# Softmax attention: six first projections in two banks, the bias product among the first units, part of the weight split on VectorE

## The chip, the cores and the metric

The kernel runs on one core of a Trainium2 chip. The metric is the device time of one execution in microseconds (us), the median of several runs. TensorE multiplies matrices into the banks of PSUM; VectorE, ScalarE and GpSimd do the element-wise work, each with its own in-order queue; semaphores order the engines against each other.

## The reference

A two-layer decoder on 32 sequences of 128 tokens with 128 features. Six blocks run one after the other, each with a residual sum and a layer norm behind it: gated recurrence, linear attention, top-1 experts, state space, softmax attention, top-8 experts. The change touches the fifth alone, which computes this (16 heads of 64, a context of 120 rows for each sequence, cut to the core):

```python
q = (query_sequence @ Wq + bq).reshape(b, tq, H, DQ)
kv = key_value_sequence @ Wkv + bkv
k = kv[..., :H * DK].reshape(b, tkv, H, DK)
v = kv[..., H * DK:].reshape(b, tkv, H, DV)
scores = jnp.einsum('bqhd,bkhd->bhqk', q, k) / jnp.sqrt(jnp.float32(DK))
scores = jnp.where(key_value_padding_mask[:, None, None, :], neg_inf, scores)
scores = jnp.where(causal[None, None, :, :], scores, neg_inf)
attn = jax.nn.softmax(scores, axis=-1)
out = jnp.einsum('bhqk,bkhd->bqhd', attn, v).reshape(b, tq, H * DV)
return out @ Wo + bo
```

The value bias is not added to v. Since the attention weights of a row sum to one, it adds the same row to every output, bv @ Wo + bo, which the kernel computes once ("the bias product").

## The kernel before

Every block is written as five instruction streams, one for each engine, with the order written out by hand and a semaphore for every hand-over. A block begins when all engines have left the block before it. All weights of the softmax block are in SBUF long before it begins.

**Split products.** The projections are computed in three matmuls each: every operand is split into a high part (rounded by ScalarE's copy into the matmul's type, lines L1772 and L1775 for the weights, L1731 and L1733 for the turned X and context) and a low part (the rest, a subtraction: GpSimd's L1707 for the weights, VectorE's L1926 and L1928 for X and context). `product` (matmuls at L1815) adds high times high, high times low and low times high. The three weight slices of 128x1024 are queries, keys and values.

**Groups and units.** The 32 sequences are eight groups of four. A group's X and context are turned on TensorE (`turn_xc`, L1807 and L1809) into one bank, `v_bank`, emptied by ScalarE (`xc_out`) and VectorE (`xc_lower`). For each group there are 16 query and key projections (`qk_project`; even ones are queries, odd ones keys, each a chunk of 128 features), in two halves of eight heads. They all go into one bank, `qk_bank`, which ScalarE empties with the bias added (`qk_out`, L1741 and L1743) before the next may begin. The first six of the first half (numbers 0 to 5) are run ahead of the loop over units, numbers 6 and 7 in unit -4.

A unit is one sequence and one half of the heads; there are 64. In unit u each engine works at several units at once: TensorE transposes probabilities of u (`turn`, L1861), runs the projections two at a time, the output product of u-1 (L1886), the scores of u+3 (L1851), the values of u (L1873) and the value projection of u+4. VectorE adds the mask for u+3 (`masked`, L1938), takes the maximum (`tops`, L1943) and for u+2 the sum (`sums`, L1949). GpSimd subtracts the maximum for u+3 (L1674) and scales u+2 (L1678). ScalarE takes the exponential of u+2 (L1755). So the first scores are in unit -3, and the first transposes of probabilities in unit 0.

**The start.** ScalarE scales the query bias (L1770), rounds the query and key weights, empties the two turned tiles and rounds the value weights. VectorE spreads the value bias over 128 columns into the first two chunks of the still unused query tile (L1976, `bv_wide`). TensorE turns X and then the context in the same bank, runs the bias product (16 matmuls, L1895) into `out_bank`, and the six projections; VectorE adds the output bias to the product (L1980). GpSimd makes the causal mask, the low parts of all three weight slices and the mask of the first group (L1683, L1685).

Of the kernel before, what the change touches and what calls it, by code (L numbers as in the profile page):

```python
# [22 lines left out]
P = 128  # L23
# [4 lines left out]
GB = 4  # L28
# [1590 lines left out]
def softmax_attention(nc, X, ctx, w, ident, eps, loaded, n_loads):  # L1619

    with ExitStack() as stack:
# [19 lines left out]
        vare, rstd = m.sb("vare", [P, GB]), m.sb("rstd", [P, GB])  # L1641
        bv_wide = qT[:, 0:2, :].rearrange("p c (k t) -> p (c k) t", t=P)

        consts_ready, mask_ready, x_plus, bias_ready = m.sem("consts_ready"), m.sem("mask_ready"), m.sem("x_plus"), m.sem("bias_ready")
        w_rounded, w_ready, xc_turned, xc_high, xc_ready = m.sem("w_rounded"), m.sem("w_ready"), m.sem("xc_turned"), m.sem("xc_high"), m.sem("xc_ready")
# [19 lines left out]
        def seqs_of(g):  # L1665
            return X[:, g * GB:(g + 1) * GB, :]

        @block.gpsimd
        def _(pool):
# [53 lines left out]
        def _(act):  # L1723
            def xc_out(n):
                g, c = divmod(n, 2)
                act.wait_ge(xc_turned, n + 1)
                if g >= 2:
                    act.wait_ge(qk_product, 2 * CHUNKS5 * (g - 1))
                    act.wait_ge(v_product, PER * (g - 1))
                if c == 0:  # L1730
                    act.activation(xT[0][g % 2][:], v_bank[:], ACT.Copy).then_inc(xc_high, 1)  # L1731
                else:
                    act.activation(cT[0][g % 2][:], v_bank[:, 0:NC], ACT.Copy).then_inc(xc_high, 1)  # L1733

            def qk_out(h, i):
                c, k = HALF * (h % 2) + i // 2, i % 2
                act.wait_ge(qk_product, 2 * HALF * h + i + 1)
                if h >= 2:
                    act.wait_ge(scores_ready, 2 * GB * (h - 1))
                if k == 0:  # L1740
                    last = act.activation(qT[:, c, :], qk_bank[:], ACT.Identity, bias=bq[:, c:c + 1], scale=scale)  # L1741
                else:
                    last = act.activation(kT[:, c, :], qk_bank[:, 0:NC], ACT.Identity, bias=w["bk"][:, c:c + 1])  # L1743
                last.then_inc(qk_ready, 1)
# [53 lines left out]
        def _(pe):  # L1798
            def turn_xc(n):
                g, c = divmod(n, 2)  # L1800
                if n:
                    pe.wait_ge(xc_ready, n)
                if g:
                    pe.wait_ge(v_ready, PER * (g - 1) + 4 + c)
                for s in range(GB):
                    if c == 0:
                        last = pe.transpose(v_bank[:, s * T:(s + 1) * T], X[:, g * GB + s, :], ident[:])  # L1807
                    else:
                        last = pe.transpose(v_bank[:, s * S2:(s + 1) * S2], ctx[:, g * GB + s, :], ident[0:S2, 0:S2])  # L1809
                last.then_inc(xc_turned, 1)  # L1810
# [10 lines left out]
            def qk_project(h, i):  # L1821
                c, k, g = HALF * (h % 2) + i // 2, i % 2, h // 2
                n = 2 * HALF * h + i
                if n:
                    pe.wait_ge(qk_ready, n)
                pe.wait_ge(w_ready, k + 1)
                pe.wait_ge(xc_ready, 2 * g + 2)
                if k == 0:
                    last = product(qk_bank[:], of_weight(0, c * P, (c + 1) * P), [t[g % 2][:] for t in xT])
                else:  # L1830
                    last = product(qk_bank[:, 0:NC], of_weight(1, c * P, (c + 1) * P), [t[g % 2][:] for t in cT])
                last.then_inc(qk_product, 1)

            def v_project(n):
                g, s, side = n // PER, n % GB, (n // GB) % 2
                if n:
                    pe.wait_ge(v_ready, n)
                pe.wait_ge(w_ready, SLICES)
                pe.wait_ge(xc_ready, xc_before(n - 4))
# [79 lines left out]
        def _(dve):  # L1919
            seq = Steps(dve, dve_steps, 0)  # L1920

            def xc_lower(n):
                g, c = divmod(n, 2)
                dve.wait_ge(xc_high, n + 1)
                if c == 0:
                    dve.tensor_tensor(xT[1][g % 2][:], v_bank[:], xT[0][g % 2][:], ALU.subtract).then_inc(xc_ready, 1)  # L1926
                else:
                    dve.tensor_tensor(cT[1][g % 2][:], v_bank[:, 0:NC], cT[0][g % 2][:], ALU.subtract).then_inc(xc_ready, 1)  # L1928

            def masked(u):  # L1930
# [3 lines left out]
                if u >= 4:  # L1934
                    dve.wait_ge(p_turned, u - 3)
                else:
                    dve.wait_ge(w_ready, SLICES)
                dve.tensor_tensor(prob[u % 4].rearrange("p (a h) k -> p a h k", a=2), score_bank[:, :, 0:NC].rearrange("p a (h k) -> p a h k", k=S2),  # L1938
# [36 lines left out]
            dve.wait_ge(loaded["L1_xattn"], 16 * n_loads["L1_xattn"])  # L1975
            dve.tensor_copy(bv_wide, over_last(w["bv"][:], P)).then_inc(consts_ready, 1)  # L1976
            xc_lower(0)
            xc_lower(1)
            dve.wait_ge(bias_ready, 1)
            dve.tensor_tensor(out_b[:], out_bank[:, 0:D], w["bo"][:], ALU.add).then_inc(bias_ready, 1)  # L1980
            for u in range(-4, UNITS + 4):
# [7 lines left out]
                if 0 <= u + 3 < UNITS:  # L1989
                    masked(u + 3)  # L1990
                    tops(u + 3)
                if 0 <= u + 2 < UNITS:
                    sums(u + 2)
                if k == 0 and g >= 1:
                    residual(g - 1)


# [585 lines left out]
```

## Time and profile before

| | us |
|---|---|
| median of 3 runs (lowest to highest) | 1457.36 (1455.9 to 1459.4) |
| profiled execution, its own time | 1455.36 |
| profiled execution, span from first to last instruction | 1453.2 |
| first instruction of the softmax block | 652.9 |
| first instruction of the block after it | 1119.1 |

Busy shares of the span: TensorE 83%, its weight loads 69%, VectorE 62%, ScalarE 59%, GpSimd 50%. The mean granted clock of TensorE is 0.891 of full speed.

The profile is one execution seen by the hardware profiler. A stretch is named by microseconds from the first instruction. Matmuls are pipelined, so the duration of one is longer than the spacing of two, and their ends are modelled. A row in order of time names the engine (PE is TensorE, PEld its weight loads, DVE VectorE, ACT ScalarE, POOL GpSimd), the line, the tiles written and read, the number of instructions merged into it and, in brackets, how long the engine had been idle and what ended that. The granted clock is 1.00 at 2.4 GHz and 0.50 at 1.2 GHz.

### The profile page before, as it was taken

How to read it: one execution, taken by the hardware profiler on the slowest of the kernel's cores; microseconds unless marked ns; L12 is line 12 of the kernel's file. 1: busy time of each engine (PE TensorE's matmuls, PEld its weight loads, DVE VectorE, ACT ScalarE, POOL GpSimd, SP SyncE). 2: the span in 40 equal slices, each digit the busy share in tenths (PEclk: the TensorE clock that was granted, in tenths of full speed). 3: DMA queues.
4: the chain of work that ended last, by engine and by line, in shares of the span. 5: the costliest groups of instructions: out<-in, count | busy, mean ns of one | idle time of the engine just before them, and what ended most of it. 6: DMA issues, size and time to landing. Idle time of an engine off the chain costs nothing. (4 is left out here: it accounts for less than half of the span.)

```text
span 1453.2 us, 23741 instructions
## 1 busy us (share of the span) xinstructions
PE 1210.5 (83%) x7924; PEld 996.3 (69%) x7924; DVE 906.7 (62%) x2071; ACT 861.4 (59%) x1688; POOL 728.0 (50%) x698
## 2 busy tenths in 40 slices
PE   3774898573992588867999999999997899999997
PEld 1333798573992466655778778778786788888885
DVE  3773599571543469862556656666664587777665
ACT  2674998511760468754666666666664555555554
POOL 4431778462007101123557557557564576767665
PEclk9897899755995599986999999999998699999999
DMA  8603940011212400000000000000000244443431
GB/s 149 205 0 112 291 132 2 1 41 55 63 29 63 104 1 1 1 1 0 2 1 1 2 1 2 1 1 1 2 2 1 69 123 128 124 127 124 128 123 58
DMA packets 103834, 82.53 MB, mean 57 GB/s; under 512 B 17273, under 2 KB 82723, under 8 KB 103587
## 3 DMA queue, kind: packets, MB, share of 16 engines
q1 hardware_dynamic: 99458, 76.35, 18.6%
q0 software_dynamic: 2048, 4.20, 1.0%
q8 instruction: 66, 1.08, 0.3%
q10 hardware_dynamic: 2208, 0.47, 0.2%
q14 instruction: 54, 0.43, 0.1%
HBM read 54.38 MB, written 26.61 MB: 56 GB/s over the span
## 5 line engine op out<-in xcount | busy, mean ns | idle before, releaser
L2179 POOL TENSOR_TENSOR t_hidden_part<-t_hidden,t_hidden_part 128x512 fp32r<-128x512 f32 x136 | 175.7, 1293 | 92.9 <-ACT t_hidden_part L2229 92.3
L2249 ACT ACTIVATE t_act_gate<-t_bank 128x512 f32<-128x512 f32 x136 | 81.0, 596 | 99.7 <-PE t_bank L2299 99.7
L2486 DVE TENSOR_TENSOR t_bank<-t_act_gate,t_bank 128x512 f32<-128x512 f32 x128 | 88.9, 694 | 65.5 <-PE t_bank L2299 34.6
L2299 PE MATMUL t_bank<-t_xT_high,t_wT_high 128*128 128x512 f32 x272 | 108.6, 399 | 0.4
L2299 PE MATMUL t_bank<-t_xT_low,t_wT_high 128*128 128x512 f32 x272 | 106.9, 393 | 0.0
L2299 PE MATMUL t_bank<-t_xT_high,t_wT_low 128*128 128x512 f32 x272 | 106.4, 391 | 0.0
L1674 POOL TENSOR_TENSOR L_xattn_Wkv<-L_xattn_Wkv,sa_top 128x960 f32<-128x960 f32 x32 | 57.3, 1791 | 67.8 <-DVE sa_top L1943 67.8
L2493 DVE TENSOR_TENSOR t_hidden<-t_bank,t_combine 128x512 f32<-128x512 f32 x128 | 88.4, 691 | 4.1
L2229 ACT ACTIVATE t_hidden_part<-t_hidden 128x512 fp32r<-128x512 f32 x136 | 84.9, 624 | 7.9 <-DVE t_hidden L2493 7.4
L1743 ACT ACTIVATE sa_kT<-sa_bank,L_xattn_bk 128x480 f32<-128x480 f32 x64 | 42.2, 660 | 75.0 <-PE sa_bank L1815 74.9
L2299 PE MATMUL t_bank<-t_hidden_part,t_wT_high 128*128 128x512 f32 x272 | 86.3, 399 | 0.3 <-POOL t_hidden_part L2179 0.3
L966 POOL DMA_INDIRECT t_x_in<-sorted_y,t_y_row x32 | 30.5, 953 | 110.4 <-DMA sorted_y<-t_y_out 101.0
L1851 PE MATMUL sa_wide<-sa_kT,sa_qT 64*128 64x120 f32 x1024 | 78.4, 296 | 0.0
L1761 ACT ACTIVATE sa_probT<-sa_wide 120x1024 f32<-120x1024 f32 x64 | 65.6, 1026 | 20.0 <-PE sa_wide L1861 20.0
L1938 DVE TENSOR_TENSOR L_xattn_Wkv<-sa_wide,sa_mask 128x960 f32<-128x960 f32 x32 | 37.0, 1155 | 62.0 <-PE sa_wide L1851 62.0
L1886 PEld LDWEIGHTS sa_bank<-L_xattn_Wo,sa_attT 128*128 128x128 f32 x512 | 70.5, 202 | 6.9 <-issue 1.0
L1886 PE MATMUL sa_bank<-L_xattn_Wo,sa_attT 128*128 128x128 f32 x512 | 72.0, 287 | 1.5 <-DVE X L1956 0.8
L1851 PEld LDWEIGHTS sa_wide<-sa_kT,sa_qT 64*128 64x128 f32 x1024 | 66.3, 199 | 9.5 <-issue 2.9
L1674 POOL TENSOR_TENSOR L_xattn_Wq<-L_xattn_Wq,sa_top 128x960 f32<-128x960 f32 x16 | 28.6, 1791 | 87.0 <-DVE sa_top L1943 87.0
L1873 PE MATMUL sa_bank<-sa_probT,sa_v 120*64 120x128 f32 x1024 | 70.0, 279 | 0.4 <-ACT sa_probT L1761 0.4
L1873 PEld LDWEIGHTS sa_bank<-sa_probT,sa_v 120*64 120x64 f32 x1024 | 54.6, 136 | 20.6 <-issue 19.3
L1509 DVE SCALAR_TENSOR_TENSOR ss_conv<-ss_raw,L_attn_conv_w,ss_conv 128x512 f32<-128x512 f32 x72 | 53.9, 750 | 21.8 <-ACT ss_conv L1382 20.1
(419 smaller groups left out, 3528.5 us busy)
## 6 DMA issues: line engine op xcount, KB each, us to landing
t_combine<-weights_of SPq DMA_DIRECT2D x256, 128.0 KB, 2.9
sorted_x<-X SPq DMA_DIRECT2D x1, 18880.0 KB, 69.4
t_x_in<-sorted_x SPq DMA_DIRECT2D x39, 64.0 KB, 1.8
sorted_y<-t_y_out SPq DMA_DIRECT2D x3, 768.0 KB, 4.1
X<-in_x SPq DMA_DIRECT2D x4, 512.0 KB, 8.1
L_ffn_fc<-in_L_ffn_expert_fc SPq DMA_DIRECT2D x1, 2048.0 KB
L_ffn_proj<-in_L_ffn_expert_proj SPq DMA_DIRECT2D x1, 2048.0 KB
out<-X SPq DMA_DIRECT2D x8, 256.0 KB, 3.1
```

What stands on the lines that cost most here:

```text
L1509: last = dve.scalar_tensor_tensor(conv[c][:], raw[c][:, :, k:k + T], w["conv_w"][:, c, k:k + 1], conv[c][:], ALU.mult, ALU.add)
L1674: pool.tensor_tensor(prob[u % 4], prob[u % 4], over_last(top[u % 4][:], S2), ALU.subtract).then_inc(below_ready, 1)
L1761: act.activation(probT[:], turn_bank[0:S2].rearrange("p a (h t) -> p (a h) t", t=T), ACT.Copy).then_inc(probT_ready, 1)
L1851: last = pe.matmul(score_bank[:, odd, h * S2:(h + 1) * S2], qT[r, c, s * T:(s + 1) * T], kT[r, c, s * S2:(s + 1) * S2], start=True, stop=True)
L1873: last = pe.matmul(pv_bank[DEPTH5 * odd:DEPTH5 * (odd + 1), h * T:(h + 1) * T], v[:, s, at:at + DEPTH5], probT[:, HALF * odd + h, :], star ...
L1886: last = pe.matmul(out_bank[:, s * D:(s + 1) * D], attT[:, h, :], w["Wo"][:, HALF * side + h, :], start=(u % PER == 0 and h == 0), stop=(u ...
L2179: pool.tensor_tensor(parts[1][u % (LAG1 + 1)][:], hidden[u % 4][:], parts[0][u % (LAG1 + 1)][:], ALU.subtract).then_inc(hidden_ready, 1)
L2229: act.activation(parts[0][u % (LAG1 + 1)][:], hidden[u % 4][:], ACT.Copy).then_inc(high_ready, 1)
L2249: act.activation(act_gate[u % 2][:], gate_bank[u % 2][:], ACT.Silu).then_inc(act_ready, 1)
L2299: done = pe.matmul(dst[:], weights[k], moving[l], start=(first and n == 0), stop=(last and n == 2))
L2486: dve.tensor_tensor(dst[:], act_gate[u % 2][:], up_bank[u % 2][:], ALU.mult).then_inc(product_ready, 1)
L2493: dve.tensor_tensor(hidden[u % 4][:], up_bank[u % 2][:], combine[n % AHEAD1][:], ALU.mult).then_inc(weighed, 1)
```

## The change

- The tile of the turned context of group 0 goes to `turn_bank` instead of `v_bank`, and its transposes no longer wait for the first tile to be emptied (`turned_in`).
- Projections 1, 3 and 5 go to `pv_bank` instead of `qk_bank` (`qk_in`). Projections 2 to 6 wait for the copy out of the one but the one before, 7 and later for the one before.
- ScalarE's order at the start is: query weights, the two turned tiles, key weights, value weights, query bias. It then waits for all four of these and runs an exponential over one column (`warm`), ahead of which the table of the exponential is loaded.
- The low part of the key weights is computed by VectorE behind its subtractions; GpSimd keeps those of queries and values.
- The bias product moves from ahead of the projections to the beginning of unit -1, and the addition of the output bias to unit 0, between `tops` and `sums`. The spread value bias lies in the last two chunks of the query tile.

```diff
-        bv_wide = qT[:, 0:2, :].rearrange("p c (k t) -> p (c k) t", t=P)
+        warm = m.sb("warm", [P, 1])
+        bv_wide = qT[:, 6:8, :].rearrange("p c (k t) -> p (c k) t", t=P)
...
+        def turned_in(n):
+            return turn_bank[:, 0, :] if n == 1 else v_bank[:]
+
+        def qk_in(n):
+            return pv_bank if n in (1, 3, 5) else qk_bank
...
@@ pool
-            for k in range(SLICES):
+            for k in (0, 2):
                 pool.wait_ge(w_rounded, k + 1)
                 pool.tensor_tensor(w_low[:, k, :], raw[k], w_high[:, k, :], ALU.subtract).then_inc(w_ready, 1)
@@ act
-            act.activation(bq[:], w["bq"][:], ACT.Copy, scale=scale).then_inc(consts_ready, 1)
-            for k in range(2):
-                act.activation(w_high[:, k, :], raw[k], ACT.Copy).then_inc(w_rounded, 1)
+            act.activation(w_high[:, 0, :], raw[0], ACT.Copy).then_inc(w_rounded, 1)
             xc_out(0)
             xc_out(1)
-            act.activation(w_high[:, 2, :], raw[2], ACT.Copy).then_inc(w_rounded, 1)
-            act.wait_ge(bias_ready, 1)
-            act.wait_ge(consts_ready, 1)
+            for k in (1, 2):
+                act.activation(w_high[:, k, :], raw[k], ACT.Copy).then_inc(w_rounded, 1)
+            act.activation(bq[:], w["bq"][:], ACT.Copy, scale=scale).then_inc(w_rounded, 1)
+            act.wait_ge(w_rounded, SLICES + 1)
+            act.activation(warm[:], bq[:, 0:1], ACT.Exp, scale=0.0)
             for i in range(6):
                 qk_out(0, i)
@@ pe
-                if n:
+                if n >= 7:
                     pe.wait_ge(qk_ready, n)
-                pe.wait_ge(w_ready, k + 1)
+                elif n >= 2:
+                    pe.wait_ge(qk_ready, n - 1)
+                if k == 0:
+                    pe.wait_ge(w_ready, 1)
+                else:
+                    pe.wait_ge(early_ready, 2)
                 pe.wait_ge(xc_ready, 2 * g + 2)
...
             turn_xc(0)
             turn_xc(1)
-            pe.wait_ge(consts_ready, 2)
-            for c in range(CHUNKS5):
-                last = pe.matmul(out_bank[:, 0:D], bv_wide[:, c, :], w["Wo"][:, c, :], start=(c == 0), stop=(c == CHUNKS5 - 1))
-            last.then_inc(bias_ready, 1)
             for i in range(6):
                 qk_project(0, i)
             for u in range(-4, UNITS + 1):
+                if u == -1:
+                    pe.wait_ge(early_ready, 1)
+                    for c in range(CHUNKS5):
+                        last = pe.matmul(out_bank[:, 0:D], bv_wide[:, c, :], w["Wo"][:, c, :], start=(c == 0), stop=(c == CHUNKS5 - 1))
+                    last.then_inc(bias_ready, 1)
@@ dve
-            dve.tensor_copy(bv_wide, over_last(w["bv"][:], P)).then_inc(consts_ready, 1)
+            dve.tensor_copy(bv_wide, over_last(w["bv"][:], P)).then_inc(early_ready, 1)
             xc_lower(0)
             xc_lower(1)
-            dve.wait_ge(bias_ready, 1)
-            dve.tensor_tensor(out_b[:], out_bank[:, 0:D], w["bo"][:], ALU.add).then_inc(bias_ready, 1)
+            dve.wait_ge(w_rounded, 2)
+            dve.tensor_tensor(w_low[:, 1, :], raw[1], w_high[:, 1, :], ALU.subtract).then_inc(early_ready, 1)
...
+                if u == 0:
+                    dve.wait_ge(bias_ready, 1)
+                    dve.tensor_tensor(out_b[:], out_bank[:, 0:D], w["bo"][:], ALU.add).then_inc(bias_ready, 1)
                 if 0 <= u + 2 < UNITS:
                     sums(u + 2)
```

## Rows read from the trace of the kernel before

**Rows 1.** Stretches: length, then busy us (instructions) by engine, TensorE's clock, DMA share, GB/s.

```profile
652.90:660.42 7.52, 5.23 (x24) 4.86 (x25) 2.10 (x3) 4.10 (x6) 6.87 (x6) 0.50 0.01 2
660.42:673.47 13.05, 8.39 (x21) 4.31 (x20) 0.29 (x1) 4.04 (x6) 3.55 (x3) 0.63 0.00 1
673.47:679.95 6.48, 5.70 (x12) 3.56 (x13) 0.00 (x0) 1.94 (x3) 0.00 (x0) 0.50 0.00 0
679.95:691.55 11.60, 10.54 (x73) 7.67 (x72) 7.26 (x8) 8.25 (x11) 5.33 (x3) 0.94 0.00 0
691.55:1115.00 423.45, 405.69 (x3603) 335.25 (x3602) 263.65 (x356) 273.79 (x380) 257.86 (x161) 0.98 0.01 1
```

**Rows 2.** Waits from 652 to 720: waited for, us in total, times, longest.

```profile
DVE L_xattn_Wq L1938 <- PE sa_wide L1851: 25.4, 2, 20.8
```

**Rows 3.** In order of time, the start: start, duration, engine, line, operation.

```profile
652.91 0.21 ACT L1770 ACTIVATE sa_bq<-L_xattn_bq 128x8 f32<-128x8 f32 x1 [0.28 <-PEq L1251]
...
652.93 1.09 PE L1807 MATMUL sa_bank<-ident,X 128*128 128x128 f32 x4 [6.49 <-PEq L1251]
653.03 1.04 ACT L1772 ACTIVATE sa_w_high<-L_xattn_Wq 128x1024 fp32r<-128x1024 f32 x1
...
654.25 2.35 POOL L1707 TENSOR_TENSOR sa_w_low<-L_xattn_Wq,sa_w_high 128x1024 fp32r<-128x1024 f32 x1 [0.43 <-ACT sa_w_high L1772]
654.92 0.57 ACT L1731 ACTIVATE sa_xT<-sa_bank 128x512 fp32r<-128x512 f32 x1
655.53 0.69 DVE L1926 TENSOR_TENSOR sa_xT<-sa_bank,sa_xT 128x512 fp32r<-128x512 f32 x1 [1.85 <-ACT sa_xT L1731]
...
657.13 3.64 PE L1895 MATMUL sa_bank<-L_xattn_Wo,sa_qT 128*128 128x128 f32 x16
...
660.42 0.96 PE L1815 MATMUL sa_bank<-sa_xT,sa_w_high 128*128 128x512 f32 x2
```

**Rows 4.** In order of time, projections 4 and 5, then the first value projection.

```profile
668.72 1.22 PE L1815 MATMUL sa_bank<-sa_xT,sa_w_high 128*128 128x512 f32 x2 [0.75 <-ACT sa_kT L1743]
...
671.14 1.17 PE L1815 MATMUL sa_bank<-sa_cT,sa_w_high 128*128 128x480 f32 x2 [0.78 <-ACT sa_qT L1741]
...
677.26 0.63 PE L1815 MATMUL sa_bank<-sa_w_high,sa_cT 128*120 128x512 f32 x1
...
677.69 0.63 PE L1815 MATMUL sa_bank<-sa_w_low,sa_cT 128*120 128x512 f32 x1
```

**Rows 5.** In order of time, the first units.

```profile
681.88 1.16 DVE L1938 TENSOR_TENSOR L_xattn_Wq<-sa_wide,sa_mask 128x960 f32<-128x960 f32 x1 [20.79 <-PE sa_wide L1851]
...
683.41 0.73 PE L1815 MATMUL sa_bank<-sa_xT,sa_w_high 128*128 128x512 f32 x2
...
684.31 1.16 PE L1851 MATMUL sa_wide<-sa_kT,sa_qT 64*128 64x120 f32 x16
...
684.41 0.69 ACT L1741 ACTIVATE sa_qT<-sa_bank,sa_bq 128x512 f32<-128x512 f32 x1 [0.42 <-PE sa_bank L1815]
685.12 1.28 ACT L1755 ACT_TABLE_LOAD   x1
...
688.02 0.73 PE L1815 MATMUL sa_bank<-sa_xT,sa_w_high 128*128 128x512 f32 x2 [1.01 <-ACT sa_kT L1743]
...
691.55 1.09 PE L1861 MATMUL sa_wide<-ident,L_xattn_Wq 128*120 128x128 f32 x8
```

**Rows 6.** A line of another block: count, duration ns least/median/most, first and last start.

```profile
L821 DVE TENSOR_TENSOR la_spread<-la_att,la_own_run x24: 1224/1852/2303, 164.5 to 263.6; 128x1024 f32<-128x1024 f32 x24
```

**Rows 7.** Stretch around the first scores, columns as in rows 1.

```profile
679.00:682.00 3.00, 3.00 (x20) 2.24 (x19) 0.12 (x1) 1.06 (x2) 0.00 (x0) 0.59 0.00 0
```

**Rows 8.** In order of time, one output product at the full clock.

```profile
709.50 1.05 PE L1886 MATMUL sa_bank<-L_xattn_Wo,sa_attT 128*128 128x128 f32 x8
```

**Rows 9.** Stretches around the turned contexts of groups 2 and 6, columns as in rows 1.

```profile
750.00:760.00 10.00, 8.15 (x57) 6.69 (x57) 5.96 (x14) 4.92 (x7) 3.54 (x2) 0.83 0.00 1
...
970.00:980.00 10.00, 8.15 (x78) 6.56 (x76) 7.02 (x16) 5.61 (x9) 3.54 (x2) 1.00 0.00 0
```

More of the change, by code:

```diff
@@ L1730, in xc_out @@
                 if c == 0:
-                    act.activation(xT[0][g % 2][:], v_bank[:], ACT.Copy).then_inc(xc_high, 1)
+                    act.activation(xT[0][g % 2][:], turned_in(n), ACT.Copy).then_inc(xc_high, 1)
                 else:
-                    act.activation(cT[0][g % 2][:], v_bank[:, 0:NC], ACT.Copy).then_inc(xc_high, 1)
+                    act.activation(cT[0][g % 2][:], turned_in(n)[:, 0:NC], ACT.Copy).then_inc(xc_high, 1)
             def qk_out(h, i):
@@ L1740, in qk_out @@
                 if k == 0:
-                    last = act.activation(qT[:, c, :], qk_bank[:], ACT.Identity, bias=bq[:, c:c + 1], scale=scale)
+                    last = act.activation(qT[:, c, :], qk_in(2 * HALF * h + i)[:], ACT.Identity, bias=bq[:, c:c + 1], scale=scale)
                 else:
-                    last = act.activation(kT[:, c, :], qk_bank[:, 0:NC], ACT.Identity, bias=w["bk"][:, c:c + 1])
+                    last = act.activation(kT[:, c, :], qk_in(2 * HALF * h + i)[:, 0:NC], ACT.Identity, bias=w["bk"][:, c:c + 1])
                 last.then_inc(qk_ready, 1)
@@ L1800, in turn_xc @@
                 g, c = divmod(n, 2)
-                if n:
+                if n >= 2:
                     pe.wait_ge(xc_ready, n)
@@ L1806, in turn_xc @@
                     if c == 0:
-                        last = pe.transpose(v_bank[:, s * T:(s + 1) * T], X[:, g * GB + s, :], ident[:])
+                        last = pe.transpose(turned_in(n)[:, s * T:(s + 1) * T], X[:, g * GB + s, :], ident[:])
                     else:
-                        last = pe.transpose(v_bank[:, s * S2:(s + 1) * S2], ctx[:, g * GB + s, :], ident[0:S2, 0:S2])
+                        last = pe.transpose(turned_in(n)[:, s * S2:(s + 1) * S2], ctx[:, g * GB + s, :], ident[0:S2, 0:S2])
                 last.then_inc(xc_turned, 1)
@@ L1823, in qk_project @@
                 n = 2 * HALF * h + i
-                if n:
+                if n >= 7:
                     pe.wait_ge(qk_ready, n)
-                pe.wait_ge(w_ready, k + 1)
+                elif n >= 2:
[4 more added lines that the diff above has]
+                    pe.wait_ge(early_ready, 2)
                 pe.wait_ge(xc_ready, 2 * g + 2)
                 if k == 0:
-                    last = product(qk_bank[:], of_weight(0, c * P, (c + 1) * P), [t[g % 2][:] for t in xT])
+                    last = product(qk_in(n)[:], of_weight(0, c * P, (c + 1) * P), [t[g % 2][:] for t in xT])
                 else:
-                    last = product(qk_bank[:, 0:NC], of_weight(1, c * P, (c + 1) * P), [t[g % 2][:] for t in cT])
+                    last = product(qk_in(n)[:, 0:NC], of_weight(1, c * P, (c + 1) * P), [t[g % 2][:] for t in cT])
                 last.then_inc(qk_product, 1)
@@ L1837, in v_project @@
                     pe.wait_ge(v_ready, n)
-                pe.wait_ge(w_ready, SLICES)
+                pe.wait_ge(w_ready, 2)
                 pe.wait_ge(xc_ready, xc_before(n - 4))
@@ L1925, in xc_lower @@
                 if c == 0:
-                    dve.tensor_tensor(xT[1][g % 2][:], v_bank[:], xT[0][g % 2][:], ALU.subtract).then_inc(xc_ready, 1)
+                    dve.tensor_tensor(xT[1][g % 2][:], turned_in(n), xT[0][g % 2][:], ALU.subtract).then_inc(xc_ready, 1)
                 else:
-                    dve.tensor_tensor(cT[1][g % 2][:], v_bank[:, 0:NC], cT[0][g % 2][:], ALU.subtract).then_inc(xc_ready, 1)
+                    dve.tensor_tensor(cT[1][g % 2][:], turned_in(n)[:, 0:NC], cT[0][g % 2][:], ALU.subtract).then_inc(xc_ready, 1)
             def masked(u):
@@ L1936, in masked @@
                 else:
-                    dve.wait_ge(w_ready, SLICES)
+                    dve.wait_ge(w_ready, 2)
+                    dve.wait_ge(early_ready, 2)
                 dve.tensor_tensor(prob[u % 4].rearrange("p (a h) k -> p a h k", a=2), score_bank[:, :, 0:NC].rearrange("p a (h k) -> p a h k", k=S2),
@@ L1995, in _ @@
                     residual(g - 1)
+E1, WIDTH1 = 32, 64
+CLUSTERS, MEMBERS = 8, 4
+OPEN = 4
+TOPK, SCALE1 = 8, 2.5
+PAIRS1 = E1 * WIDTH1 // P
+UNITS1 = PAIRS1 + 1
+CHUNK1 = 2 * GB
+AHEAD1, FIRST1, LAG1 = 6, 8, 4
+TAKEN = -2e30
 E1, WIDTH1 = 32, 64
```

2 lines of the change are left out of this document (1 added, 1 removed).

## The prediction

> **What bounds the kernel now.** The first view to read is the page's share of busy time, in the table above: TensorE is busy for 83% of the span, more than any other engine. That is a mean over six blocks that run one after the other, so it says nothing of the stretch that the edits touch. The second view is therefore the same busy times in five stretches of the softmax block [rows 1]. From 691.55 us to its end TensorE is busy for 405.69 of 423.45 us at a granted clock of 0.98. There the block is bound by TensorE, and only less work on it, or less waiting, would shorten it. In the 38.65 us ahead of that, nobody is bound by throughput: TensorE is busy for 8.39 us of 13.05 in the second stretch, and its clock is at the lower of its two levels (1.2 GHz) for most of the time, 0.63 in that stretch and 0.50 in the next. The waits say who suffers: VectorE sits 20.8 us until the first scores come [rows 2]. No other work of the kernel runs meanwhile, so each microsecond taken off the way to the first scores moves all that follows.
>
> The third view is the order of time in that way. It has three legs. (a) From the start at 652.9 to the first projection at 660.42 [rows 3]: TensorE turns X, waits for ScalarE and VectorE to empty the one bank, turns the context, then runs the bias product, sixteen matmuls in 3.64 us, and only then the first projection. (b) Projections 0 to 5 in one bank, 660.42 to 673.47 [rows 1, 4]: a matmul triple, ScalarE's copy out, the next triple, so neither engine overlaps the other; from 668.72 to 671.14 one such step takes 2.42 us [rows 4]. (c) Projections 6, 7 and 8, the first value projection and the scores, 673.47 to the first mask addition at 681.88, 8.41 us, again at the lower clock [rows 1, 5].
>
> **The change, leg by leg.** All sums are made against the profiled execution: 1455.36 us, with a span of 1453.2; the median of the runs is 1457.36, 2.0 us above it, and I add that at the end.
>
> (a) *Start.* ScalarE begins with the high part of the query weights at 652.91, without the eight bias columns (0.21) before it. It takes 1.04 us [rows 3], so it is done at 653.95, and GpSimd's low part follows 0.18 us behind, as it does now (654.07 to 654.25), for 2.35 us: ready at 656.48. Meanwhile the eight transposes go into two banks without a wait. Four take 1.09 us, eight about 2.0: done at 654.95. ScalarE's copies (0.57 each) end at 654.63 and 655.53, VectorE's subtractions (0.69) at 655.36 and 656.25. So the last thing that the first projection waits for is GpSimd, and it starts at 656.55 in place of 660.42: **3.9 us gained**. The bias product that stood there goes into leg (d).
>
> (b) *Six projections in two banks.* Projection 0 runs at the lower clock: a triple issues one matmul each 0.43 us (677.26 to 677.69), 1.28 in all, and its copy out could start 1.65 us after its start (the step of 2.42 less a copy of 0.69 and two hand-overs of 0.04) [rows 4, 5]. Projection 1 needs the key weights' low part, now on VectorE. ScalarE rounds these weights after its two copies, 655.5 to 656.55, and the wait for that stands ahead of VectorE's subtraction; behind it on VectorE is only the first mask addition, which has nothing to do for 13 us. The trace of before has no such subtraction on VectorE; the nearest row is a product of two 128x1024 tiles in SBUF, 1.22 us at the least, 1.85 in the median and 2.30 at the most [rows 6]. I take the least, since GpSimd is between its two subtractions (656.48 to 657.6) for most of that time: ready at 657.85, the moment at which projection 0 has been issued anyway. The most, 2.30, would delay projection 1 by 1.1 us and, as what follows shows, the whole by 0.5.
>
> The Trainium skill (SBUF — State Buffer, Who interferes with whom) states that a VectorE instruction with both inputs in SBUF contends with a GpSimd instruction that reads SBUF. By that rule the subtraction would be nearer its middle row, as GpSimd's value weights begin 0.3 us before it ends; the sum would then lose some 0.2 us, and the rows' spread of 1.22 to 2.30 us [rows 6] is of a kind with it.
>
> Next ScalarE: value weights (1.04) to 657.5, the bias columns to 657.65, then the new wait for all four and a tiny exponential, ahead of which its table is loaded: 1.28 us, the load that stands at 685.12 now [rows 5]. I give the exponential itself 0.2, as the eight columns take. So the first copy out starts at 659.15 though projection 0 was ready at 658.2; queued behind are all copies out. Copy 0 ends at 659.85 and projection 2 starts there; copy 1 ends at 660.5. From here the pace is the slower of TensorE's issue and a bank's round. At the lower clock issue is 1.28 us a projection; at the full one a round (1.00 from 683.41 to the copy, the copy's 0.69, and two hand-overs of 0.04) takes 1.77 us for two projections, 0.88 each [rows 5]. Four steps lead to projection 6: 3.5 us if the clock is up, 5.1 if not. Today the clock comes up twice. Once it is close behind 660.42 (0.50 till then, 0.63 on the mean of the next stretch), some 3.3 us after the dense stream of the bias product began at 657.13 [rows 1, 3]. The other time it is near 681.5 (0.59 on the mean of 679 to 682, so 0.5 us of three at the full level), 4.2 us after the first value projection, which closed up behind projection 7 at 677.26 [rows 4, 7]. A stream from 656.55, with a hole of 0.3 us ahead of projection 2, would thus get it between 660 and 663, its hole counted. I take 4.5: projection 6 at 664.35. The leg is 7.8 us in place of 13.05: **5.2 gained**.
>
> (c) *Projections 6 to 8.* These stay in one bank, but at the full clock. Round of 6: 1.77; of 7: 1.71, with the value projection under it; then 0.90 to the scores (683.41 to 684.31), their 1.16 and a hand-over of 0.04 to the mask addition [rows 5]. That is 5.6 us in place of 8.41: **2.8 gained**; at the lower clock nothing. Mask addition at 669.95 in place of 681.88. The other inputs are there: GpSimd's value weights by 660 and its mask, three steps later, by 663.
>
> (d) *The bias product comes back* at unit -1, ahead of projection 12. Eight such matmuls take 1.05 us at the full clock [rows 8], sixteen 2.1. TensorE idles 1.01 us at that very place today, until 688.02, for ScalarE's copy behind an exponential [rows 5]. So 2.1 less 1.0: **1.1 lost**. The bounds are 0 (all hidden) and 2.6 (3.64 at the lower clock less 1.0). The loss stays, because the transposes of unit 0 begin at 691.55 with no slack on TensorE. Its wait for VectorE's copy is void (done by 653.7). The copy lands in the last quarter of the query tile, which is first written by ScalarE behind that same projection. The addition of the output bias (0.3 us at the size of a small operation) goes to unit 0 on VectorE, with the third unit's sum behind it; that sum leads to GpSimd's scaling, which is queued behind GpSimd's own subtraction, so I cost it at nothing, and at 0.3 if that cover is gone. The table load taken out of unit -2 gives back 0.27 us on ScalarE, which lies under the bias product now: nothing.
>
> Sum: -3.9 - 5.2 - 2.8 + 1.1 = **-10.8 us**. The profiled execution would take 1444.6, the median 1446.5. The mechanism that remains is the mean clock of the long stretch, which the shift in time may alter by one or two falls: a fall costs 17% of 10 us, 1.7 us, and it comes behind some of the waits for the turned context and not behind others [rows 9].
>
> **Rivals.** *The lower clock holds through the projections.* In the one-bank chain TensorE was busy for 5.70 of 6.48 us and the clock stayed at 0.50 [rows 1]; alternating banks also leave holes, above all the 0.8 us between projections 6 and 7. Against it: from 685 on, with holes of a microsecond, the full clock held (0.94 over that stretch [rows 1]). Then projection 6 starts at 664.95 and 8.41 us follow as now: mask addition at 673.4, 8.5 gained, 1.1 lost: -7.4, a median of 1450.0. The Trainium skill (TensorE: Matmul & The Clock Gate, A second HAM failure mode: psum-queue depth-cycling) says that cycling through banks leaves TensorE short idles often enough that its clock goes up and down. By that rule this rival would be the forecast.
>
> *More than that.* The bias product hides wholly and the clock is up by 660: -3.9 - 5.8 - 2.8 = -12.5, or with one fall less in the long stretch -14.2: 1443.2 to 1444.9.
>
> *It does not matter.* Another engine would have to set the first scores, such as GpSimd's weights. Ready by 660, they are 6 us early: near zero would need that plus the bias at full price. 1457.4.
>
> *Slower.* The shifted phase makes the clock fall behind all seven waits for the turned context, and stay low for twice as long. Rows 9 give the price: 1.7 a fall today, in five of the seven groups; 14 prices less 5 is +15.3, which less 10.8 is +4.5: 1461.9. It decides from 8.1 prices more than now. For it speaks that the falls do vary; against it, that no fall in this stretch has lasted that long.
>
> **How the numbers follow.** Forecast 0.62, lower clock 0.20, more 0.10, no effect 0.04, slower 0.04. A run of this kernel tells a change from none at about 0.2%, 2.9 us. The first three lie beyond that: faster 0.92, same 0.04, slower 0.04. The forecast alone spans, with the bias at 0 to 2.6, the clock's rise at 660 to 663 and a fall more or fewer, though not all at one end, 1443.5 to 1449.5. The range that leaves out 2 in 10 reaches to the lower-clock case and to most of the larger one: 1442.5 to 1451.5.
>
> **What would show it.** First projection near 656.5; VectorE's 128x1024 subtraction near 1.2 us; the table load before the first copy out, which starts near 659.1; projections 1, 3 and 5 no longer waiting for the copy just before; granted clock near 1.0 from some 661 on; mask addition near 670; sixteen bias matmuls of about 2.1 us near 675 to 677; transposes of unit 0 near 680.7. Wrong it would be if the clock column stays at 0.5 beyond 664, if the first copy is held beyond 660, or if later groups lose what the start has gained.

## The result and the profile after

| | before | after |
|---|---|---|
| median of 4 runs, us | 1456.63 (1455.5 to 1459.4) | 1442.85 (1439.89 to 1444.41) |
| ratio, 95% interval | | 0.9899 (0.9882 to 0.9915) |
| profiled execution, us | 1455.36 | 1442.3 |
| span, us | 1453.2 | 1440.2 |

The kernel is faster by 13.8 us on the medians, by 13.1 in the profiled executions. (The ratio is an estimate over the runs and not the quotient of the two medians, which is 0.9905, inside the interval.) The forecast was 10.8: the direction was right and so was the mechanism of the start, legs (a) to (c), but two terms of the sum failed, the cost of the bias product and the nothing set down for the long stretch, and the size came out too small. By the median the time lies just inside the lower end of the stated range, 1442.5, by the ratio (0.9899 of 1456.63 is 1441.9) just outside it. The block itself goes from 466.25 us (652.9 to the next block's first instruction) to 452.45; what is ahead of it and behind it varies by itself, as the last experiments show.

The same five stretches as in [rows 1], cut at the same events: start, first projection, projection 6, first scores on TensorE, transposes of unit 0, statistics of the last group. Columns as there.

```profile
653.40:657.05 3.65, 1.89 (x8) 1.54 (x8) 2.25 (x4) 3.35 (x5) 3.11 (x4) 0.50 0.00 0
657.05:664.23 7.18, 6.78 (x18) 4.41 (x19) 1.08 (x1) 5.57 (x10) 5.11 (x3) 0.68 0.01 2
664.23:668.56 4.33, 3.50 (x12) 2.00 (x12) 0.00 (x0) 2.52 (x4) 0.00 (x0) 1.00 0.00 0
668.56:679.85 11.29, 11.24 (x90) 8.98 (x89) 7.16 (x8) 6.75 (x10) 5.33 (x3) 1.00 0.01 2
679.85:1101.80 421.95, 404.19 (x3603) 333.78 (x3601) 263.93 (x357) 273.93 (x380) 257.86 (x161) 0.98 0.01 1
```

The lengths fall from 7.52 to 3.65, 13.05 to 7.18 and 6.48 to 4.33; the fourth falls by 0.31 and the long one by 1.5 at the same 0.98. Before, TensorE was busy for 8.39 us of 13.05 in the second stretch, now for 6.78 of 7.18, and the third runs at 1.00 where it ran at 0.50.

The start after, in order of time (columns as in [rows 3]):

```profile
654.64 2.36 POOL L1714 TENSOR_TENSOR sa_w_low<-L_xattn_Wq,sa_w_high 128x1024 fp32r<-128x1024 f32 x1 [0.33 <-ACT sa_w_high L1777]
...
656.90 1.23 DVE L1994 TENSOR_TENSOR sa_w_low<-L_xattn_Wkv,sa_w_high 128x1024 fp32r<-128x1024 f32 x1 [0.29 <-ACT sa_w_high L1781]
...
657.05 1.22 PE L1822 MATMUL sa_bank<-sa_xT,sa_w_high 128*128 128x512 f32 x2 [1.74 <-POOL sa_w_low L1714]
...
657.89 2.46 POOL L1714 TENSOR_TENSOR sa_w_low<-L_xattn_Wkv,sa_w_high 128x1024 fp32r<-128x1024 f32 x1 [0.89 <-ACT sa_w_high L1781]
657.93 1.28 ACT L1784 ACT_TABLE_LOAD   x1
...
659.33 0.67 ACT L1748 ACTIVATE sa_qT<-sa_bank,sa_bq 128x512 f32<-128x512 f32 x1
...
660.05 1.22 PE L1822 MATMUL sa_bank<-sa_xT,sa_w_high 128*128 128x512 f32 x2 [0.15 <-ACT sa_qT L1748]
...
662.48 0.74 PE L1822 MATMUL sa_bank<-sa_xT,sa_w_high 128*128 128x512 f32 x2
...
664.23 0.74 PE L1822 MATMUL sa_bank<-sa_xT,sa_w_high 128*128 128x512 f32 x2
...
669.79 1.16 DVE L1952 TENSOR_TENSOR L_xattn_Wq<-sa_wide,sa_mask 128x960 f32<-128x960 f32 x1 [11.67 <-PE sa_wide L1863]
```

The first projection is released by GpSimd's weights, as forecast. The pairs of matmuls show the clock: 1.22 us for two at 660.05, 0.74 at 662.48. VectorE's wait for the first scores is 11.67 us in place of 20.79 [rows 5]. The bias product in unit -1 and what follows:

```profile
674.51 0.40 PE L1822 MATMUL sa_bank<-sa_w_high,sa_cT 128*120 128x512 f32 x1
...
674.74 1.95 PE L1911 MATMUL sa_bank<-L_xattn_Wo,sa_qT 128*128 128x128 f32 x16
...
676.44 0.71 PE L1822 MATMUL sa_bank<-sa_xT,sa_w_high 128*128 128x512 f32 x2
...
679.85 1.04 PE L1873 MATMUL sa_wide<-ident,L_xattn_Wq 128*120 128x128 f32 x8
```

There is no hole on either side of it: the next projection starts at 676.44, when by its row the product is not yet at its end.

### The profile page after: what moved, and what is told of

It reads as the page before. It is cut to its first block and busy times, and to the rows that moved or that the text cites. A ratio compares the mean times of both kernels' runs of the same rounds, so it can differ in the third digit from the quotient of the medians.

```text
span 1440.2 us, 23745 instructions
## 1 busy us (share of the span) xinstructions
PE 1205.8 (84%) x7924; PEld 994.4 (69%) x7924; DVE 907.9 (63%) x2072; ACT 861.2 (60%) x1689; POOL 724.9 (50%) x697
## 5 line engine op out<-in xcount | busy, mean ns | idle before, releaser
L731 PE MATMUL la_bank<-L_xattn_dense_w,la_spread 128*128 128x128 f32 x512 | 62.4, 283 | 4.7 <-DVE la_res L794 4.7
```

Of the source, the lines that this page charges most:

```text
L731: last = pe.matmul(one_bank[:, at * D:(at + 1) * D], spread[(2 * g + part) % 4][:, s, e, :], w["dense_w"][:, e * D:(e + 1) * D], start=(e ...
```

## The experiments

All runs side by side. Times are from the block's first instruction, from the rows in order of time: the first projection on TensorE, the first mask addition on VectorE, ScalarE's copy of the first transposes ("unit 0"). "Rest" goes from there to the next block's first instruction. A group's length is from that copy of one group's first unit to the next group's; it is 53.6 us without and 55.15 with a fall of the clock, a short stretch at 0.50 (52.7 and 54.2 in group 0). "Falls" names the groups, 0 to 6, that have the longer one. The last group, 7, has a fall too in most runs; from its first copy to the next block it takes 44.5 us with one and 43.5 without, as in bias_first, first_and_eight, holes_filled and best.

Where the falls come is the same in all runs of the table but its last two, which have none. In each of groups 0 to 6, with a fall or without, TensorE waits 1.85 us for VectorE's subtraction on the next group's turned context, and in group 7 once about 2.06 us for GpSimd. Each fall begins within 1.4 us of the end of such a wait. Group 1 of the changed kernel, the wait and an output product at the lower clock (1.05 us at the full one [rows 8]):

```profile
742.78 0.70 PE L1822 MATMUL sa_bank<-sa_xT,sa_w_high 128*128 128x512 f32 x2 [1.85 <-DVE sa_cT L1941]
...
743.57 1.91 PE L1898 MATMUL sa_bank<-L_xattn_Wo,sa_attT 128*128 128x128 f32 x8
```

| run | first projection | first mask | unit 0 | rest | falls | block | median, us | ratio to before (95%) |
|---|---|---|---|---|---|---|---|---|
| before | 7.52 | 28.98 | 39.78 | 426.47 | 0 1 3 4 6 | 466.25 | 1456.63 | |
| before_1 | 7.54 | 29.04 | 39.83 | 426.52 | 0 1 3 4 6 | 466.35 | 1456.24 (one run) | |
| before_2 | 7.55 | 28.96 | 39.76 | 426.49 | 0 1 3 4 6 | 466.25 | 1457.78 (one run) | |
| after | 3.65 | 16.39 | 27.52 | 424.93 | 1 2 4 5 | 452.45 | 1442.85 | 0.9899 (0.9882 to 0.9915) |
| again | 3.67 | 16.28 | 27.44 | 425.01 | 1 2 4 6 | 452.45 | 1442.40 | 0.9897 (0.9884 to 0.9911) |
| after_3 | 3.62 | 16.15 | 27.31 | 425.04 | 1 3 4 6 | 452.35 | 1446.81 (one run) | |
| one_bank | 3.69 | 26.34 | 37.50 | 424.95 | 1 2 4 5 | 462.45 | 1453.23 | 0.9964 (0.9952 to 0.9976) |
| one_bank_filled | 3.71 | 21.73 | 32.89 | 426.56 | 0 1 2 4 5 | 459.45 | 1448.77 | 0.9942 (0.9927 to 0.9958) |
| banks_alone | 7.55 | 18.61 | 29.41 | 426.44 | 0 1 2 4 5 | 455.85 | 1447.67 | 0.9935 (0.9921 to 0.9949) |
| bias_first | 4.89 | 15.73 | 26.51 | 425.44 | 0 1 3 4 6 | 451.95 | 1443.71 | 0.9902 (0.9886 to 0.9919) |
| keys_on_gpsimd | 3.63 | 17.59 | 28.75 | 423.40 | 2 4 5 | 452.15 | 1442.64 | 0.9896 (0.9881 to 0.9911) |
| late_1 | 4.57 | 16.56 | 27.73 | 425.02 | 1 3 4 6 | 452.75 | 1445.69 (one run) | |
| shorter | 3.68 | 14.51 | 25.67 | 426.48 | 0 1 2 4 5 | 452.15 | 1442.86 | 0.9897 (0.9882 to 0.9912) |
| first_and_eight | 4.86 | 14.37 | 25.18 | 423.97 | 2 3 5 6 | 449.15 | 1440.58 | 0.9881 (0.9866 to 0.9896) |
| holes_filled | 3.71 | 16.34 | 27.51 | 417.74 | none | 445.25 | 1435.72 | 0.9851 (0.9828 to 0.9874) |
| best | 4.86 | 14.31 | 25.10 | 417.65 | none | 442.75 | 1434.44 | 0.9842 (0.9823 to 0.9861) |

**The changed kernel once more** (no edit).

> The changed kernel once more. My theory: four legs at the start repeat within 0.2 us each (first projection 3.65 us after the block starts, projection 6 7.2 us later, first mask addition 5.6 us later, transposes of unit 0 leave TensorE 11.1 us later), and the rest of the block, 425.0 us in the first profile against 426.4 before, varies by steps of about 1.7 us with the number of clock falls, so it need not repeat. Rival: the missing fall behind the turned context of group 1 is an effect of the change; then that group keeps the full clock again and the rest is 425.0 within 0.3.

The start repeats within 0.2 us. What the rival named came out: the rest is 425.01 and group 0, where the turned context of group 1 is awaited, is free of a fall again. But the other falls are not the same ones: group 5 has lost its fall and group 6 has one. The question goes to the last runs.

**One bank again.**

```diff
-            return pv_bank if n in (1, 3, 5) else qk_bank
+            return qk_bank
...
-                if n >= 7:
+                if n:
                     pe.wait_ge(qk_ready, n)
-                elif n >= 2:
-                    pe.wait_ge(qk_ready, n - 1)
```

> The changed kernel with all projections in one bank again. My theory: two banks pay mostly because they keep TensorE dense enough for the clock to come up. In one bank the holes keep it at the lower level: about 2.37 us a projection, projection 6 some 7.7 us later than in the changed kernel and the next leg 2.85 us longer, so 10 us slower than the changed kernel, about 1453. Rival: only the overlap counts and the clock comes up anyway; then a step takes 1.75 us, and it is 4.6 us slower, about 1447.5.

10.0 us longer in the block, 1453.23, as expected. The stretches of this run, projections 0 to 5 first (columns as in [rows 1]):

```profile
659.70:672.80 13.10, 8.69 (x17) 4.70 (x18) 1.06 (x1) 5.60 (x9) 5.09 (x3) 0.50 0.00 1
672.80:676.70 3.90, 2.60 (x6) 1.11 (x4) 0.00 (x0) 1.17 (x2) 0.00 (x0) 0.50 0.00 0
```

With the bias product gone from its front, the one-bank chain never sees the full clock. A step, 665.01 to 667.43, takes 2.42 us, as in [rows 4].

**One bank, holes filled with matmuls whose result nobody reads.**

```diff
                 last.then_inc(qk_product, 1)
+                if n < 8:
+                    for _ in range(3):
+                        pe.matmul(turn_bank[:, 1, 0:NC], w_high[:, 0, 0:P], cT[0][0][:], start=True, stop=True)
```

> The changed kernel with all projections in one bank and three matmuls of no use behind each of the first eight, into a bank that nobody reads yet, so that TensorE has hardly a hole. It parts the clock from the overlap. My theory: the clock comes up 3.5 to 5 us after the first projection and stays; from then on a step takes 1.75 us in place of 2.37 and the leg from projection 6 to the first mask addition 5.6 in place of 8.4: mask addition near 21 us after the block's start, between 16.4 (two banks) and 26.3 (one bank). Rival: the clock has little to do with it and the overlap is all; then 25 or more.

The clock comes up and stays, though the chain is the same:

```profile
656.50:661.50 5.00, 4.85 (x12) 3.43 (x12) 1.07 (x1) 3.31 (x6) 3.99 (x3) 0.55 0.01 3
661.50:675.00 13.50, 12.86 (x63) 8.92 (x62) 0.47 (x1) 5.60 (x9) 1.13 (x1) 1.00 0.00 0
```

So of the 10.0 us between one bank and two (26.34 and 16.39 to the first mask), 4.6 are the clock (26.34 to 21.73), though TensorE does more work, and 5.3 the overlap. The added matmuls do not spoil the second figure: the next projection still starts when ScalarE's copy ends (663.52 and 663.57), and the clock rises 8.2 us after the block's start here as in the changed kernel.

**The banks alone**, on the kernel before: `qk_in` and its waits as in the change, nothing else.

> The kernel before with one part of the change alone: projections 1, 3 and 5 in the second bank. My theory: nothing at the start moves (first projection 7.5 us after the block's start), but the bias product in front has the clock up, so the six run at 0.88 us each and the clock stays up: projection 6 at 12.8, first mask addition at 18.4 in place of 29.0, and the block 10.5 us shorter before the falls of the long stretch are counted (1.5 us each); a time of 1446 to 1449. Rival: the reordered start carries as much as the banks; then this gains 6 us or less.

10.4 us off the block at the same number of falls. All other parts of the change together add 2.2 us at the first mask (18.61 to 16.39), 1.9 at unit 0 (29.41 to 27.52) and 1.5 in the rest, where one fall is missing.

**The bias product ahead of the projections again.**

```diff
             turn_xc(1)
+            pe.wait_ge(early_ready, 1)
+            for c in range(CHUNKS5):
+                last = pe.matmul(out_bank[:, 0:D], bv_wide[:, c, :], w["Wo"][:, c, :], start=(c == 0), stop=(c == CHUNKS5 - 1))
+            last.then_inc(bias_ready, 1)
             for i in range(6):
                 qk_project(0, i)
             for u in range(-4, UNITS + 1):
-                if u == -1:
...
```

> The changed kernel with the bias product ahead of the projections again (output bias still added in unit 0). My theory: the product, dense at the lower clock, starts the first projection 1.9 us later but brings the clock up by then, so that the six run at 0.88 us each from the first one on: projection 6 at the same time as in the changed kernel within 0.3 us, and unit -1 loses nothing, so 0 to 0.5 us faster than the changed kernel. Rival: moving the product out is worth what it took off the start; then it is 1.4 us slower or more.

The first projection is 1.24 us later (1.9 expected) and the first mask 0.66 earlier. The rows show why: the product runs while GpSimd's weights are awaited, and the clock is up when it ends.

```profile
657.25 3.39 PE L1907 MATMUL sa_bank<-L_xattn_Wo,sa_qT 128*128 128x128 f32 x16
...
660.39 0.71 PE L1822 MATMUL sa_bank<-sa_xT,sa_w_high 128*128 128x512 f32 x2
```

Two matmuls take 0.71 from the first projection on, against 1.22 in the changed kernel. Unit 0 comes 1.0 us earlier; the rest takes 0.5 of it back (a fall more, a last group shorter by 1.0), and the times cannot be told apart (0.9902 and 0.9899, intervals overlapping). Moving the product gained nothing.

**The key weights' rest on GpSimd again** (`for k in range(SLICES)` there, the line on VectorE gone).

> The changed kernel with the key weights' low part on GpSimd again. My theory: projection 1 waits for GpSimd until about 659.4 in place of 658.2 (block starting at 653.4), projections 2 and 3 start 0.65 us later, the clock comes up at the same time or little later, and the first mask addition is 0.7 to 1.3 us later. Rival: ScalarE's table load hides it all, as the first copy out starts at 659.3 anyway; then under 0.2 us.

1.2 us later at the first mask: the table load does not hide it. Projection 2 starts 0.7 us later (7.35 after the block's start, 6.66 in the changed kernel). The other 0.5 is the clock, and there I was wrong: it comes up near 665.2, 11.3 us after the block's start in place of 8.2.

```profile
661.22:665.00 3.78, 3.78 (x11) 2.80 (x10) 0.00 (x0) 2.01 (x3) 3.56 (x3) 0.50 0.01 2
```

The time is the same, as the profile of this run has three falls in place of four.

**The start shifted by one more copy on ScalarE.**

```diff
+            for _ in range(1):
+                act.activation(kT[:, 0:2, :].rearrange("p c t -> p (c t)"), raw[0][:, 0:2 * NC], ACT.Copy)
             act.activation(w_high[:, 0, :], raw[0], ACT.Copy).then_inc(w_rounded, 1)
```

> The changed kernel with one more copy of 0.9 us ahead on ScalarE, which does nothing but shift the start. My theory: first projection and first mask addition 0.9 us later, and in the long stretch each group is again either 53.6 or 55.15, with other groups taking the longer time. Rival: which groups fall is a property of the program; then the same ones as in the changed kernel (groups 1, 2, 4 and 5 counted from 0).

A miss of mine: the first projection starts 0.9 us later, the first mask only 0.2 to 0.4, by the three profiles of the changed kernel. Projection 2 then follows 2.64 us behind the first (3.0 in the changed kernel, where TensorE stands idle for a copy out), and the clock comes up at the same distance from the block's start. This run, whose block begins at 655.3, and then the changed kernel, whose block begins at 653.4, each in the microsecond in which the clock rises:

```profile
663.00:664.00 1.00, 1.00 (x5) 0.78 (x4) 0.00 (x0) 0.56 (x2) 0.92 (x2) 0.78 0.00 0
```

```profile
661.05:662.05 1.00, 1.00 (x5) 0.75 (x3) 0.00 (x0) 0.31 (x1) 0.92 (x2) 0.74 0.07 16
```

A mean of 0.78 puts the rise near 663.4, 8.1 us after the start; 0.74 puts it near 661.6, 8.2 after it. So the first projection's start alone did not set the first mask. The groups that fall are not those of the first profile, but their number is again four.

**Eight projections in two banks, and the value weights' rounding on VectorE** (so that ScalarE loads its table 1 us earlier).

```diff
-            return pv_bank if n in (1, 3, 5) else qk_bank
+            return pv_bank if n in (1, 3, 5, 7) else qk_bank
...
-            for k in (1, 2):
-                act.activation(w_high[:, k, :], raw[k], ACT.Copy).then_inc(w_rounded, 1)
+            act.activation(w_high[:, 1, :], raw[1], ACT.Copy).then_inc(w_rounded, 1)
...
+            dve.tensor_copy(w_high[:, 2, :], raw[2]).then_inc(early_ready, 1)
```

> The changed kernel with projection 7 in the second bank and the value weights' rounding on VectorE behind its subtraction, so that ScalarE loads its table 1 us earlier. My theory: the first copy out starts 5.3 us after the block's start (5.9 now), projection 2 follows 0.6 earlier, projection 7 does not wait: first mask addition near 15.1 (16.3 now). Rival: the clock's rise sets the pace of the six, not ScalarE; then only the 0.8 of projection 7 is gained, 15.5 to 15.7.

1.8 us earlier at the first mask, more than expected, and 0.3 off the block: group 0 has a fall again (54.2 us), and nothing of it is left in the time.

**Bias product first, and eight projections in two banks.**

> Bias product ahead of the projections again and projection 7 in the second bank too, the rest as in the changed kernel. My theory: the wait of projection 7 for the copy of 6 goes (0.8 us), and unit -1 loses nothing: transposes of unit 0 copied out 25.6 us after the block's start (27.5 in the changed kernel), so 1.5 to 2 us faster than the changed kernel at the same number of falls. Rival: projections 7 and 8 only wait elsewhere, for ScalarE; then at most 0.5 us better than with the bias product first alone (26.5).

Unit 0 at 25.18, 2.3 us earlier than in the changed kernel, with four falls in groups 0 to 6 and none in the last: 3.3 us off the block, of which 1.0 is the last group. 1440.58, a ratio of 0.9881.

**The long stretch's holes filled**, with matmuls into a bank that is free then and that nobody reads.

```diff
                     turn_xc(2 * (u // PER + 1) + u % PER)
+                    if u % PER == 1:
+                        pe.wait_ge(attT_ready, u)
+                        for _ in range(8):
+                            pe.matmul(pv_bank[:, 0:NC], w_high[:, 0, 0:P], cT[0][u // PER % 2][:], start=True, stop=True)
```

> The changed kernel with eight matmuls of no use in the hole of 1.85 us that TensorE has in each of groups 0 to 6 while it waits for the next group's turned context. My theory: the falls of the clock in the long stretch come from these holes and cost 1.56 us each (a group is 55.15 us with one and 53.59 without); with the holes filled none of the seven groups has one, each takes 53.6 or less, and the kernel is 6 to 7 us faster than the changed one with its four falls, about 1436. Rival: the falls come from elsewhere, or the added matmuls push the group back by as much; then 1442 or more.

All seven groups take 52.7 to 53.6 us and the clock is 1.00 over the whole stretch. The first row is this run, the second the changed kernel:

```profile
681.95:1094.00 412.05, 406.85 (x3645) 334.86 (x3644) 262.05 (x354) 273.42 (x378) 257.91 (x161) 1.00 0.01 1
```

```profile
679.85:1093.00 413.15, 397.35 (x3535) 327.92 (x3534) 262.97 (x354) 270.35 (x376) 254.83 (x159) 0.98 0.01 1
```

In group 1 the wait is now taken up by the added matmuls:

```profile
741.68 2.00 PE L1920 MATMUL sa_bank<-sa_cT,sa_w_high 128*128 128x480 f32 x8
```

7.2 us off the block (four falls at 1.56 and 1.0 in the last group), 0.9851. So the falls of groups 0 to 6 come of these waits. The last 1.0 is not of the filling itself: the 2.06 us of group 7 stay open in this run, and no fall follows them. **All of it together**, bias first, eight projections, holes filled:

> Bias product first, eight projections in two banks and the holes filled. My theory: the gains add up, 27.5 - 25.2 = 2.3 us at the start and the falls: about 1434. Rival: they share a cause and do not add; then no better than with the holes filled alone.

442.75 us in the block and 1434.44 us, the quickest version. The two gains add up in the block (2.5 us, 2.3 expected), while the medians differ by 1.3, within what their intervals allow.

**Three more profiles**, two of the kernel before and one of the changed one, unedited.

> The kernel before again, for its profile. The median fell by 14 to 15 us, the profiled block by 13.7, and only 12.2 of that at equal falls of the clock. My theory: the one profiled execution of before was among its quicker ones, and others have one or two falls more in the long stretch (groups of 55.15), so that 6 or 7 of its 7 groups fall. Rival: the long stretch keeps its five falls and the time lies in the blocks ahead of it (before 652.9), where the change has no part.

> As the run before it, a further execution of the kernel before: theory, six or more of seven groups with a fall where the time is above 1457; rival, five, and a later start of the block.

> A third profile of the changed kernel. Theory: three to five groups of seven with a fall, not always the same ones, the start the same within 0.2 us; rival: groups 1, 2, 4 and one more each time.

For the kernel before my theory is wrong and the rival right; for the changed one it is the other way round. The block of the kernel before takes 466.25 to 466.35 us in all three, always with five falls in the same groups (and one in the last), and the changed one 452.35 to 452.45, always with four, not always the same, group 0 free each time. What varies from run to run is outside: the block begins between 652.8 and 656.5 in these profiles, and what follows it takes 333.9 to 335.9. So the change is worth 13.9 us in the block, and the ratio, 14.7 us of 1456.6 with an interval of 12.4 to 17.2, agrees with it.

## Why the prediction was too small

- **(a) Start**: 3.9 forecast, 3.87 measured, released by GpSimd as forecast. But this term is not worth 3.9 us on its own: 0.9 us later cost 0.2 to 0.4 in late_1, and on top of the second bank the other parts, with the first projection 3.9 earlier, gave 2.2 at the first mask (banks_alone). As I read these runs, legs (a) and (b) share a limit, the moment when the clock comes up and ScalarE is ready; that the terms add up as forecast holds for the order in which they were taken.
- **(b) Six projections**: 5.2 forecast, 5.87 measured. Projection 2 came 3.0 us after the first (3.3 expected), and the four steps from there took 4.18 (4.5 taken, 3.5 to 5.1 the bounds). The clock rose 4.5 us after the first projection, inside the stated 660 to 663. The subtraction on VectorE took 1.23, the lower bound.
- **(c) Projections 6 to 8**: 2.8 forecast, 2.85 measured, the first mask 5.56 us after projection 6.
- **(d) Bias product: the first step that failed.** 1.1 lost forecast, 0.3 to 0.4 measured (unit 0's copy 11.13 us after the first mask in place of 10.80, and of 10.78 in bias_first, where the rest of the change is the same). I set its 2.1 us against 1.01 us of idle time of the matmuls in [rows 5], whose ends are modelled. From start to start the hole is larger: the last value matmul before it began at 686.61, 1.41 us ahead of the 688.02 of [rows 5], where 0.23 is the usual spacing. Less that spacing it is 1.2 us. And the product keeps the next matmul waiting for less than the 2.1 us taken from durations: it starts at 674.74, the next projection at 676.44, 1.70 us later. Now the same two are 1.93 us apart (674.51 to 676.44), with the product between them, 0.5 more than before.

```profile
686.61 0.40 PE L1815 MATMUL sa_bank<-sa_w_high,sa_cT 128*120 128x512 f32 x1
```

- **(e) The long stretch: the larger failure.** I set it at nothing, with one fall more or fewer as chance. It gained 1.5 us: group 0 runs without a fall in all three profiles of the changed kernel and with one in all three of the one before, and four groups fall in place of five. It came with the change each time, but nothing in the change aims at it, and it does not go with how early unit 0 comes: bias_first and shorter reach unit 0 earlier still and have the fall in group 0, one_bank reaches it 10 us later and has not. So this part of the gain is luck, and its cause stays open.

Together 0.7 + 0.7 + 1.5 = 2.9, nearly all of the 3.0 us between 10.8 and the 13.8 of the two profiles' blocks. "More than that", to which I gave 0.10, is where it came out, and for part of its reasons: the bias product is nearly hidden and one fall is gone, but the clock was not up by 660.

The rival of the lower clock did not come about: 1.00 from 662 to the long stretch. Two banks in turn made TensorE's idles shorter (0.15 us at most ahead of projections 2 to 6, against 0.75 to 0.78 in one_bank), and the two one-bank runs put the sign the other way round from that rival: it is the single bank, by its idles, that keeps the clock down. Short idles do bring the clock down in the long stretch too, as holes_filled shows, but there they are waits of 1.85 us for the turned context. The Trainium skill (TensorE: Matmul & The Clock Gate, A second HAM failure mode: psum-queue depth-cycling) puts a clock that goes up and down on short idles between groups of matmuls in a kernel that cycles through PSUM banks. These traces agree on the short idles and not on the banks: with two in turn the clock was 1.00 from 662.

VectorE's subtraction took the lower bound here, and longer where it ran beside GpSimd's. In late_1, where it overlaps GpSimd's two subtractions for 1.3 us in all, it takes 1.69 us, and GpSimd's second 2.94; in the changed kernel, where it overlaps them for 0.34 us in all, 1.23 and 2.46. GpSimd takes 2.35 us for one without any overlap (two in 4.69 us in keys_on_gpsimd). The Trainium skill (SBUF — State Buffer, Who interferes with whom) states that a VectorE instruction with two inputs in SBUF contends with a GpSimd instruction that reads SBUF, and these traces agree.

```profile
659.20 1.69 DVE L1996 TENSOR_TENSOR sa_w_low<-L_xattn_Wkv,sa_w_high 128x1024 fp32r<-128x1024 f32 x1 [0.15 <-ACT sa_w_high L1783]
...
660.19 2.94 POOL L1714 TENSOR_TENSOR sa_w_low<-L_xattn_Wkv,sa_w_high 128x1024 fp32r<-128x1024 f32 x1 [0.38 <-ACT sa_w_high L1783]
```

## What to carry to other kernels

A short TensorE chain that alternates with a copy out pays twice for its holes: once for the wait, once for the lower clock at which the next product runs; here a second bank gave back 5.3 us of the one and 4.6 of the other, and no other part of the change came near it. Work that is dense and due anyway, like the bias product, can stand where it brings the clock up for what follows as well as where a hole is; here the two places came out alike. And before a gain at the start is counted as a gain in the end, look at the long stretch behind it: versions that differ by a microsecond or two at the start had from three to five falls there, at 1.56 us each.

## What the runs showed of the hardware

- TensorE matmuls whose result is not used made the kernel faster: eight in each wait of 1.85 us, in seven groups, took away four falls, 6.2 us of the 7.2 in the block, at 1435.72 against 1442.4 to 1442.85.
- In a stretch where TensorE is otherwise busy, a wait of 1.85 us was enough for a fall of the clock (1.00 to 0.50) behind it, in three to five of seven groups; with the wait filled there was none in seven.
- Which groups lose the clock is the same in repeated profiles of the kernel before (three of three) and varies in the changed one (1 2 4 5, 1 2 4 6, 1 3 4 6), while the number stays. Why the number is five in some versions, four or three in others was not settled; for these two kernels it stayed the same in three profiles each, and without the waits it is none.
